# Neighbour-weight product made once per node in the x1 stage instead of in the last stage

**Trace summary.** The page is one execution under the profiler, slowest core; times in us unless marked ns, Lnnn a source line. Parts: engine busy times, 40 slices in busy tenths (PEclk is TensorE's granted clock), DMA queues, the critical chain, the costliest instruction groups (busy, mean ns, idle before and its releaser), DMA issues. The chain is left out here.

```text
span 3710.9 us, 79026 instructions
## 1 busy us (share of the span) xinstructions
PE 2753.2 (74%) x12202; PEld 1690.9 (46%) x12203; DVE 2707.6 (73%) x9198; ACT 2733.9 (74%) x7769; POOL 2415.8 (65%) x2523
## 2 busy tenths in 40 slices
PE   7476777777677548787777877667888888888888
PEld 5344444444444335454554554463333334443357
DVE  4577777777777946666676676677888888888875
ACT  3488787878878468988998898757666666666643
POOL 1577777777775057777777777407777777777730
PEclk9678777777777766767777777758999999999999
DMA  4544444444442245555555555345444454444442
GB/s 137 165 132 135 131 136 131 134 135 130 136 130 84 69 138 162 152 161 162 151 162 152 161 162 151 113 135 153 139 144 141 141 146 139 144 139 144 139 135 70
DMA packets 235363, 512.08 MB, mean 138 GB/s; under 512 B 65041, under 2 KB 127583, under 8 KB 235164
## 3 DMA queue, kind: packets, MB, share of 16 engines
q0 software_dynamic: 120240, 331.07, 31.9%
q1 hardware_dynamic: 111260, 175.43, 14.7%
q10 hardware_dynamic: 3664, 3.67, 0.4%
HBM read 476.02 MB, written 33.95 MB: 137 GB/s over the span
## 5 line engine op out<-in xcount | busy, mean ns | idle before, releaser
L944 POOL DMA_INDIRECT ring<-h_rows,idx x1664 | 1597.1, 960 | 722.7 <-issue 362.2
L1264 PE MATMUL sum<-ring,hot 128*128 128x264 f32 (+1 forms) x3328 | 1372.2, 539 | 43.2 <-ACT ring L1039 12.4
L1039 ACT ACTIVATE ring<-ring 128x64 f32<-128x64 f32 (+1 forms) x4160 | 1187.6, 364 | 1.2 <-issue 1.2
L1088 DVE TENSOR_TENSOR acc<-acc,sum 128x264 f32 (+1 forms) x1664 | 703.7, 423 | 476.3 <-PE sum L1264 451.4
L1758 POOL DMA_INDIRECT rows<-x_rows,idx x832 | 805.3, 968 | 361.0 <-issue 206.0
L1978 PE MATMUL sum<-rows,hot 128*128 128x458 f32 x1664 | 795.6, 590 | 170.0 <-DVE hot L1873 161.2
L1264 PEld LDWEIGHTS sum<-ring,hot 128*128 128x128 f32 x3328 | 734.8, 252 | 219.3 <-issue 65.5
L1066 DVE TENSOR_SCALAR hot<-iota_row,dst_step 128x128 f32<-128x128 f32 x1664 | 501.6, 302 | 101.0 <-PE sum L1264 82.5
L1882 DVE TENSOR_TENSOR acc<-acc,sum 128x458 f32 x832 | 522.8, 628 | 50.0 <-DVE acc L1882 21.6
L1978 PEld LDWEIGHTS sum<-rows,hot 128*128 128x128 f32 x1664 | 283.2, 194 | 418.6 <-DVE hot L1873 200.9
L1776 ACT ACTIVATE distance<-iota_row,et_step 128x200 f32<-128x200 f32 x832 | 374.7, 450 | 27.3 <-issue 15.1
(11 more groups left out here) (289 smaller groups left out, 3238.8 us busy)
## 6 DMA issues: line engine op xcount, KB each, us to landing
dlow<-dst_local_by_step SPq DMA_DIRECT2D x156, 512.0 KB
ring<-h_rows,idx POOLq DMA_INDIRECT x1664
elow<-relation_by_step SPq DMA_DIRECT2D x52, 512.0 KB
rows<-x_rows,idx POOLq DMA_INDIRECT x832, 2.8
x_rows<-xin SPq DMA_DIRECT2D x52, 128.5 KB, 2.4
x_block<-x_rows SPq DMA_DIRECT2D x52, 128.0 KB
x_and_loop_rows<-x_and_loop SPq DMA_DIRECT2D x52, 128.0 KB
h_rows<-hout SPq DMA_DIRECT2D x49, 130.0 KB, 2.0
```

What stands on the lines that cost most here:

```text
L944: pool.indirect_dma_start(out=ring[:, r * U + u, 0:D + C], out_offset=None, in_=rows_d, in_offset=bass.IndirectOffsetOnAxis(ap=idx[:, r * ...
L1039: last = nc.scalar.activation(ring[:, slot, o], ring[:, slot, o], ACT.Copy, scale=ring[:, slot, D + c:D + c + 1])
L1088: v.tensor_tensor(o, o, ps[u % 4][:, 0:W], ALU.add).then_inc(s_acc, 1)
L1264: nc.tensor.matmul(ps[u % 4][:, 0:W], hot[:, u, :], ring[:, r * U + u, :], start=True, stop=True).then_inc(s_mm, 1)
```

**Timings so far.**

- median of 3 runs: 3714.77 us (3713.61 to 3716.41)
- the profiled execution: its time, its span: 3712.78 us, 3710.9 us
- TensorE busy, share of span: 2753.2 us, 74%
- VectorE busy: 2707.6 us, 73%
- ScalarE busy: 2733.9 us, 74%
- GpSimd busy: 2415.8 us, 65%
- mean granted TensorE clock: 0.815 of full speed

**Computes.**

```python
x1 = layernorm(x + gat(x))
# second layer; alpha is one number per edge
W = (W3 @ a)[:, 0]; w_src, w_dst, w_rel = W[:d], W[d:2*d], W[2*d:]
rel_e = rel_emb[etype]                       # 200 relations
score = x1[src] @ w_src + x1[dst] @ w_dst + rel_e @ w_rel
alpha = exp(leaky_relu(score))
alpha = alpha / sum(alpha over an axis of one)
msg = (x1[src] + rel_e) @ weight_neighbor * alpha
agg = segment_sum(msg, dst)
y = relu(agg) + loop_message                 # loop_message: x1 @ one of two weights
out = layernorm(x1 + y)
```

**Modification.** The stage that makes `x1` multiplies each turned block by the neighbour weights and the two score columns at once (258 columns instead of 2), and stores two arrays: `x1` itself (read by the loop's loop messages) and the product with the score beside it. The relation loop gathers rows of the product. In the last stage the feature columns of `acc` are then already the sum of products: only the two relation pieces are turned and multiplied, and VectorE adds that product to `acc` before the relu.

```diff
@@ -136,7 +136,8 @@
         sb = self.sb
         self.h1_d = nc.dram_tensor("h1_rows", (NB * P, D + HEADS), F32, kind="Internal").ap()
         self.h2_d = nc.dram_tensor("h2_rows", (NB * P, D + 1), F32, kind="Internal").ap()
-        self.x1_d = nc.dram_tensor("x1_rows", (TURNS * P, D + 1), F32, kind="Internal").ap()
+        self.x1_d = nc.dram_tensor("x1_rows", (TURNS * P, D), F32, kind="Internal").ap()
+        self.xn_d = nc.dram_tensor("x1_times_wn_rows", (NB * P, D + 1), F32, kind="Internal").ap()
         self.xl_d = nc.dram_tensor("x1_and_loop_rows", (TURNS * P, D), F32, kind="Internal").ap()
         self.dlo_d = nc.dram_tensor("dst_local_by_step", (NCH * P, P), BF16, kind="Internal").ap()
         self.elo_d = nc.dram_tensor("relation_by_step", (NCH * P, P), BF16, kind="Internal").ap()
@@ -1523,7 +1524,11 @@
         hs = sb(ctx, "h_self", [P, SELFB, D])
         x, b2 = sb(ctx, "x_all", [P, NB, D]), sb(ctx, "b2_row", [P, D])
         stats, mean, rstd = sb(ctx, "stats", [P, NB, 6]), sb(ctx, "mean", [P, NB]), sb(ctx, "rstd", [P, NB])
-        xin = sb(ctx, "xin", [P, NODE_U, D + 1])
+        xin = sb(ctx, "xin", [P, NODE_U, D])
+        xn = sb(ctx, "x_times_wn", [P, NODE_U, D + 1])
+        wx = sb(ctx, "wn_and_scores", [P, 2, D + 2])
+        s_wx, s_wsc = sem("wn_in"), sem("score_weights_beside")
+        s_nst = [sem(f"xn_stored{u}") for u in range(NODE_U)]
         xt = [sb(ctx, f"xt{i}", [P, 2, P]) for i in range(2)]
         tps = [k.psum(ctx, f"tps{i}", [P, 2, P]) for i in range(2)]
         ops = [k.psum(ctx, f"ops{i}", [P, 512]) for i in range(2)]
@@ -1535,6 +1540,10 @@
         s_st = [sem(f"x1_stored{u}") for u in range(NODE_U)]
         with nc.Block() as block:
 
+            def store_product(sp, n):
+                sp.wait_ge(s_sc, 2 * n + 1)
+                sp.dma_start(rows_of(k.xn_d, n), xn[:, n % NODE_U, :]).then_inc(s_nst[n % NODE_U], 16)
+
             @block.sync
             def _(sp):
                 for i in range(NODE_TURNS):
@@ -1543,15 +1552,21 @@
                     if i == 0:
                         sp.dma_start(b2[:, :], k.a["L0_gnn_b2"].partition_broadcast(P)).then_inc(s_b2, 16)
                         sp.dma_start(hs[:, :, :], k.h2_d[0:SELFB * P, 0:D].rearrange("(b p) d -> p b d", p=P)).then_inc(s_h, 16)
+                        sp.dma_start(wx[:, :, 0:D], k.a["L1_gnn_weight_neighbor"].rearrange("(c p) n -> p c n", p=P)).then_inc(s_wx, 16)
                 sp.wait_ge(s_zero, 1)
                 sp.dma_start(x[0:NLAST, NFULL, :], k.a["x"][NFULL * P:N, :]).then_inc(s_in[NODE_TURNS - 1], 16)
                 for n in range(NB):
                     u = n % NODE_U
-                    sp.wait_ge(s_sc, 2 * n + 1)
+                    sp.wait_ge(s_x, n + 1)
                     for row in [n] + (list(range(NB, TURNS)) if n == NB - 1 else []):
                         sp.dma_start(rows_of(k.x1_d, row), xin[:, u, :]).then_inc(s_st[u], 16)
+                    if n >= 2:
+                        store_product(sp, n - 2)
+                store_product(sp, NB - 2)
+                store_product(sp, NB - 1)
                 for u in range(NODE_U):
                     sp.wait_ge(s_st[u], 16 * (NODE_TURNS + (TURNS - NB if u == NODE_U - 1 else 0)))
+                    sp.wait_ge(s_nst[u], 16 * NODE_TURNS)
 
             @block.gpsimd
             def _(pool):
@@ -1564,6 +1579,7 @@
                 link(v.memset(k.some[:, :, :], 0.0))
                 link(v.tensor_scalar(k.some[:, 0, 0:NB], acc[:, :, D], 0.0, None, ALU.is_gt))
                 link(v.tensor_scalar(k.some[:, 1, 0:NB], k.some[:, 0, 0:NB], -1.0, 1.0, ALU.mult, ALU.add))
+                v.tensor_copy(wx[:, :, D:D + 2], k.w_score[:, :, :]).then_inc(s_wsc, 1)
                 loops.vector(dve, link)
                 dve.wait_ge(s_b2, 16)
 
@@ -1607,13 +1623,15 @@
                     last.then_inc(s_tp, 1)
 
                 turn_block(0)
+                pe.wait_ge(s_wx, 16)
+                pe.wait_ge(s_wsc, 1)
                 for n in range(NB):
                     if n + 1 < NB:
                         turn_block(n + 1)
                     pe.wait_ge(s_xt, n + 1)
                     after(pe, s_sc, 2 * (n - 1))
                     for c in range(2):
-                        last = nc.tensor.matmul(ops[n % 2][:, 0:2], xt[n % 2][:, c, :], k.w_score[:, c, :], start=(c == 0), stop=(c == 1))
+                        last = nc.tensor.matmul(ops[n % 2][:, 0:D + 2], xt[n % 2][:, c, :], wx[:, c, :], start=(c == 0), stop=(c == 1))
                     last.then_inc(s_mm, 1)
 
             @block.scalar
@@ -1629,7 +1647,8 @@
                     u = n % NODE_U
                     act.wait_ge(s_fac, n // NODE_U + 1)
                     after(act, s_st[u], 16 * (n // NODE_U))
-                    nc.scalar.activation(xin[:, u, 0:D], x[:, n, :], ACT.Identity, scale=rstd[:, n:n + 1],
+                    after(act, s_tp, n - NODE_U + 1)
+                    nc.scalar.activation(xin[:, u, :], x[:, n, :], ACT.Identity, scale=rstd[:, n:n + 1],
                                          bias=mean[:, n:n + 1]).then_inc(s_x, 1)
 
                 def copy(n):
@@ -1639,8 +1658,9 @@
 
                 def scores(n):
                     act.wait_ge(s_mm, n + 1)
-                    nc.scalar.activation(xin[:, n % NODE_U, D:D + 1], ops[n % 2][:, 0:1], ACT.Copy).then_inc(s_sc, 1)
-                    nc.scalar.activation(k.node_s[:, HEADS, n:n + 1], ops[n % 2][:, 1:2], ACT.Copy).then_inc(s_sc, 1)
+                    after(act, s_nst[n % NODE_U], 16 * (n // NODE_U))
+                    nc.scalar.activation(xn[:, n % NODE_U, :], ops[n % 2][:, 0:D + 1], ACT.Copy).then_inc(s_sc, 1)
+                    nc.scalar.activation(k.node_s[:, HEADS, n:n + 1], ops[n % 2][:, D + 1:D + 2], ACT.Copy).then_inc(s_sc, 1)
 
                 for n in range(NB + 2):
                     if n < NB:
@@ -1665,7 +1685,7 @@
     wn = k.sb(ctx, "w_neighbour", [P, 2, D])
     wr = k.sb(ctx, "rel_times_wn", [P, 2, D])
     relation_steps(k, acc, wn, wr)
-    return acc, wn, wr
+    return acc, wr
 
 
 def relation_steps(k, acc, wn, wr):
@@ -1719,7 +1739,7 @@
 
                 def load(i):
                     after(sp, s_tt, i)
-                    sp.dma_start(x1[:, :], rows_of(k.x1_d, i)[:, 0:D]).then_inc(s_x1, 16)
+                    sp.dma_start(x1[:, :], rows_of(k.x1_d, i)).then_inc(s_x1, 16)
 
                 def store(i):
                     sp.wait_ge(s_xl, i + 1)
@@ -1756,7 +1776,7 @@
                         after(pool, s_mm, n - U + 1)
                         settled(pool, k.passed)
                         pool.indirect_dma_start(
-                            out=rows[:, u, 0:D + 1], out_offset=None, in_=k.x1_d,
+                            out=rows[:, u, 0:D + 1], out_offset=None, in_=k.xn_d,
                             in_offset=bass.IndirectOffsetOnAxis(ap=idx[:, u:u + 1], axis=0)).then_inc(s_row[u], 16)
                 turns(pool, TURNS, body)
 
@@ -1980,21 +2000,21 @@
                 turns(pe, TURNS, body)
 
 
-def relation_epilogue(k, acc, wn, wr):
+def relation_epilogue(k, acc, wr):
 
 
     k.phase()
     nc, sb, sem = k.nc, k.sb, k.sem
-    chunks = [(0, P), (P, P), (ONE_HOT, P), (ONE_HOT + P, REL - P)]
+    chunks = [(ONE_HOT, P), (ONE_HOT + P, REL - P)]
     with ExitStack() as ctx:
         x = sb(ctx, "x1_and_loop", [P, NB, D])
         stats, mean, rstd = sb(ctx, "stats", [P, NB, 6]), sb(ctx, "mean", [P, NB]), sb(ctx, "rstd", [P, NB])
-        xt = [sb(ctx, f"xt{i}", [P, 4, P]) for i in range(2)]
-        tps = [[k.psum(ctx, f"tps{i}_{h}", [P, 2, P]) for h in range(2)] for i in range(2)]
+        xt = [sb(ctx, f"xt{i}", [P, 2, P]) for i in range(2)]
+        tps = [k.psum(ctx, f"tps{i}", [P, 2, P]) for i in range(2)]
         ops = [k.psum(ctx, f"ops{i}", [P, 512]) for i in range(2)]
         s_in = [sem(f"x_in{i}") for i in range(NODE_TURNS)]
-        s_tp, s_ca, s_cv, s_mm, s_add = (sem("turned"), sem("nodes_copied"), sem("relations_copied"), sem("product"),
-                                         sem("joined"))
+        s_tp, s_ca, s_mm, s_sum, s_add = (sem("turned"), sem("relations_copied"), sem("product"), sem("parts_added"),
+                                          sem("joined"))
         s_dve, s_var, s_root, s_fac, s_y, s_out = (sem("dve"), sem("variance"), sem("root"), sem("norm_factors"),
                                                    sem("normed"), sem("stored"))
         with nc.Block() as block:
@@ -2014,36 +2034,28 @@
 
             @block.tensor
             def _(pe):
-                ws = [wn[:, 0, :], wn[:, 1, :], wr[:, 0, :], wr[0:REL - P, 1, :]]
+                ws = [wr[:, 0, :], wr[0:REL - P, 1, :]]
 
                 def turn_block(n):
-                    after(pe, s_ca, n - 1)
-                    after(pe, s_cv, n - 1)
+                    after(pe, s_ca, 2 * (n - 1))
                     for q, (lo, wd) in enumerate(chunks):
```

(25 more changed lines are left out.)

**After the run.** Faster: a run takes 0.74% less time than it did.

The changed kernel takes 3688.06 us (median of 4 runs, 3686.47 to 3689.57) against 3715.04 us before, a ratio of 0.9926 with a 95% interval of 0.9914 to 0.9939: 27 us less. The profiled execution took a span of 3686.0 us, 24.9 us less than the one before.

The account below looks back on a forecast made before the run. The prediction took TensorE to bound the last stage and VectorE to bound it after the change. 3714.8 - 24 (last stage) + 2 (x1 stage) = 3693 us, range 3683 to 3705 us.

Parts of the forecast that it names:

- TensorE bounds the last stage at 2.17 us a block, and VectorE takes over.: Last stage: TensorE's 2.17 us a block, about 106 us for 49 blocks, falls to 1.1 us; VectorE's 1.33 us then bounds.
- VectorE needs 83 us, so the stage gives back 24 us.: Last stage: VectorE's 65 + 11 us of work become about 83 us at 18.47 of 20 us busy, against about 106.
- The rest of the sum: Last stage, VectorE besides the join's 0.48 us: addition 0.42, statistics 0.43 us a block, 11 us small instructions, busy 18.47 of 20.
- a seventh group of small instructions: Last stage: seven variance and two factor instructions of about 0.17 us per seven blocks, 11 us in all on VectorE.
- The x1 stage costs 2 us more.: x1 stage: products grow from 2 to 258 columns, VectorE still sets the pace, 2 us more expected.
- the allowance for slow first blocks and a longer last one: x1 stage: the 2 us added for slow first blocks and a longer last block.
- If the clock stayed at 0.50 there, the kernel would be slower by 6 us.: x1 stage: TensorE at 2.2 us a block costs 30 us, kernel near 3721 us; chance 0.03 for slower by over 0.2%.
- The row of the like stage: First layer's epilogue: same 258-column product under busy VectorE got clock 0.93, so 1.1 to 1.2 us a block in x1 stage.
- The loop does not change.: Relation loop: gathers rows of the same length, so no change in time.

**Why the prediction came out, and which terms were off.**

SBUF is the core's working memory, PSUM the one in which TensorE's products are summed; the join is VectorE's one instruction for the relu and the addition of `x1` and its loop message.

The kernel went from 3715.0 to 3688.1 us (ratio 0.9926). The main cause is the last stage, which multiplies each of 49 blocks of nodes and was bound by TensorE: it lost half of its products and transposes and fell from 127.2 to 99.5 us, 27.7 us. With the last stage alone put back the kernel took as long as before (ratio 1.0004), and with TensorE's removed work alone put back, as transposes that nobody reads and products with weights of zero, also (0.9999; the stage took 124.5 us).

*TensorE bounds the last stage at 2.17 us a block, and VectorE takes over.* Right. Over most of the stage the chain of waits is VectorE's three instructions one behind the other, 1.38 us a block; in three places TensorE stands on it for about three blocks. With VectorE's addition left out the stage fell another 15.7 us, so VectorE was the bound; it then waited 8.3 us for products, so TensorE, at 1.1 us a block, comes next.

*VectorE needs 83 us, so the stage gives back 24 us.* Right in kind and too small in size. The time from the first join or addition to the end of the last statistics was 106.6 us before and 78.9 us after. The term that was mis-sized is the join, relu and addition in one instruction. It was taken as 0.48 us, from the same instruction in the x1 stage, whose operands also lie in SBUF. It measured 0.425 us, 2.7 to 2.9 us less for the stage. Which memory the operands lie in was not what mattered: the join took 0.422 us before, from PSUM. The other row has its scalar in a column of SBUF, the join has a constant; with a column given to the join it took 484 ns. The rest of the sum comes out: it had 76 us of VectorE's work, less those 3 it is 73 us, and at 18.47 us busy of 20 that is 79 us. That it does so to the microsecond is partly luck. The sum counts a seventh group of small instructions (1.6 us) that comes after the last statistics, and has no term for the 2.0 us in which VectorE waited for products.

The Trainium skill, "VectorE: DVE Perf Modes", section "The TRN2 errata — SBUF-src ops pay a fixed extra latency per instruction", gives (N + 151) / 0.96 ns for a float32 `tensor_tensor` addition of N elements, checked there at 512 and 2048; as an estimate that is 424 ns for 256. The trace agrees within 1%, with 420 ns for the addition, one of whose operands lies in PSUM.

*The x1 stage costs 2 us more.* It did not: 98.9 us against 99.7 us. The product grew from 2 to 258 columns, but TensorE's granted clock went from 0.50 (1.2 GHz) to 1.00 (2.4 GHz), and VectorE set the pace on either side (78.2 us and 78.1 us up to its last statistics). Whatever the slow first blocks cost did not show at the end of the stage: the stretch from VectorE's last statistics to the loop's first gather was 20.8 us instead of 21.5 us. The step that failed is the allowance for slow first blocks and a longer last one. Four further kernels with the new product in this stage and a changed last stage took 99.1, 99.2, 99.2 and 101.2 us for it; in the last of these the granted clock fell to 0.83 in the 10 us from 2490 us, late in the stage, and the stretch behind VectorE's last statistics was 22.7 us. In one with 99.2 us the same 0.83 lay earlier (from 2460 us) and cost nothing that shows. So some of the 2 us can come up in an execution whose clock falls late.

*If the clock stayed at 0.50 there, the kernel would be slower by 6 us.* It did not stay: 0.57 in the first 10 us of the products, then 1.00, much as in the first layer's epilogue, which has the same product and got 0.93. The row of the like stage was the right one to go by. What the stage takes with that product at 0.50 throughout is shown by no run.

*The loop does not change.* Right: 1074.1 and 1074.3 us. The rows that it gathers have 257 numbers in either kernel.

**What to carry to other kernels.**

A linear step can be moved from a stage where TensorE is the bound to one where VectorE is and TensorE has room. What it gives is the old pace less the next engine's, here 2.17 against 1.38 us and the small instructions, not the whole of the work removed. Work out the next bound instruction by instruction, and take each length from a row that is alike in every operand, the scalar included.

**What the runs showed of the hardware.**

- VectorE's `scalar_tensor_tensor` on 128x256 float32 took 425 ns with a constant as scalar and 484 ns with a column of SBUF, all else the same; with a constant and one operand in PSUM it took 422 ns.
- TensorE's clock did not follow its busy time. The x1 stage before had TensorE busy 15.71 of 20 us, with products of 2 columns, at clock 0.50 over its whole length; with products of 258 columns it was busy 16.36 of 20 us at 1.00. Even windows in which it was busy for 5.00 of 5 us, as the one from 2445 us, stayed at 0.50. The Trainium skill, "TensorE: Matmul & The Clock Gate", section "What's actually happening", says that a monitor sets half or full rate by how busy the array has recently been; the two levels are seen here, but the busy time of a profile's window did not tell which one was granted.
- A TensorE that is no longer the bound can become it again for a few blocks. In the last stage after the change its clock fell after a wait: TensorE stood still for 1.99 us up to 3629.06 us, and from 3630 to 3633 us the granted clock was 0.50. In the windows of that stage

```profile
3625.00:3630.00 5.00, 2.95 (x15) 2.11 (x14) 4.52 (x16) 2.01 (x8) 0.00 (x0) 0.99 0.00 0
3630.00:3635.00 5.00, 5.00 (x20) 3.91 (x19) 4.18 (x12) 2.86 (x10) 0.00 (x0) 0.67 0.54 184
```

it is busy for the whole of a window at a mean of 0.67 while VectorE is busy 4.18 of 5 us instead of 4.52. The chain has such pieces in three places, at the start of the stage and at about 3629 and 3663 us, the second of them

```profile
3629.06 1.33 PE ops L2052 x4
3630.81 1.71 PE ops L2052 x4
3632.95 1.11 PE ops L2052 x4
```

where the four records of a block take up to 1.71 us, twice the 0.87 us that four records took with the full clock, and the block 2.14 us instead of 1.38 us.
- Stretches of unchanged code differed by some us between executions and kernels, on two chips: the start of the x1 stage lay between 2409.9 and 2422.1 us in six traces, and the loop took 1074.0 to 1077.7 us. The length of a stage is the better measure of a change in it than the span.
